# ScalarE in place of SyncE asks for the experts' weights, 0.4 half sequence later in the order

### Which function is being tuned?

```python
x = x + 0.5 * ffn(layernorm(x))
x = x + dilated_attention(layernorm(x))
x = x + 0.5 * ffn(layernorm(x))

# ffn: attention, then the experts
h = layernorm(x + o) * g1 + b1
probs = softmax(h @ wg); topv, topi = top_k(probs, 2)
h1 = gelu(einsum('bsd,edf->ebsf', h, w1) + bb1)
y = einsum('ebsf,efd->ebsd', h1, w2) + bb2
moe = einsum('ebsd,bse->bsd', y, w)
return layernorm(h + moe) * g2 + b2
```

### Which lines change?

The function that asks for a tile's weights moves from SyncE's program to ScalarE's, with the same waits, and its three places in the order grow by 0.4.

```diff
-    "scatter2": 12.578, "scatter3": 13.235, "load_tiles0": 13.754, "load_tiles": 12.816, "load_weights0": 13.277,
-    "load_weights1": 13.29, "load_weights2": 13.802, "turn_tiles0": 14.681, "turn_tiles": 14.346, "first0": 14.982,
+    "scatter2": 12.578, "scatter3": 13.235, "load_tiles0": 13.754, "load_tiles": 12.816, "load_weights0": 13.677,
+    "load_weights1": 13.69, "load_weights2": 14.202, "turn_tiles0": 14.681, "turn_tiles": 14.346, "first0": 14.982,
...
-    "ACT": ("turn", "project", "bias", "exps", "weigh", "merge", "gate", "turn_tiles", "first", "long_turn", "long_scores"),
+    "ACT": ("turn", "project", "bias", "exps", "weigh", "merge", "gate", "turn_tiles", "first", "load_weights", "long_turn",
+            "long_scores"),
...
-    "SP": ("spread", "load_tiles", "load_weights", "store_tiles", "store"),
+    "SP": ("spread", "load_tiles", "store_tiles", "store"),
...
-            def load_weights(s, t):
-                if t == 0:
-                    sp.wait_ge(places_ready, s + 1)
-                if (s, t) == (0, 0):
-                    sp.wait_ge(packed_in, 16 * PACKED)
-                k = tile_no(s, t)
-                if k >= WEIGHTS:
-                    freed(sp, ("second",) + tile_of(k - WEIGHTS))
-                row = sp.value_load(expert_at[0:1, s % 2, t:t + 1], min_val=0, max_val=(E - 1) * P)
-                sp.dma_start(weights[:, k % WEIGHTS, :], packed[bass.ds(row, P), :]
-                             ).then_inc(weights_in[k % WEIGHTS], 16)
...
+            def load_weights(s, t):
+                if t == 0:
+                    sc.wait_ge(places_ready, s + 1)
+                if (s, t) == (0, 0):
+                    sc.wait_ge(packed_in, 16 * PACKED)
+                k = tile_no(s, t)
+                if k >= WEIGHTS:
+                    freed(sc, ("second",) + tile_of(k - WEIGHTS))
+                row = sc.value_load(expert_at[0:1, s % 2, t:t + 1], min_val=0, max_val=(E - 1) * P)
+                sc.dma_start(weights[:, k % WEIGHTS, :], packed[bass.ds(row, P), :]
+                             ).then_inc(weights_in[k % WEIGHTS], 16)
```

More of the change, by code:

```diff
@@ L403, in store @@
                     store_sequence(c, q)
-            pieces = {"spread": spread, "load_tiles": load_tiles, "load_weights": load_weights,
+            pieces = {"spread": spread, "load_tiles": load_tiles,
                       "store_tiles": store_tiles, "store": store}
@@ L750, in _ @@
             pieces = {"turn": turn, "project": project, "bias": bias, "exps": exps, "weigh": weigh, "merge": merge, "gate": gate,
-                      "turn_tiles": turn_tiles, "first": first, "long_turn": long_turn, "long_scores": long_scores}
+                      "turn_tiles": turn_tiles, "first": first, "load_weights": load_weights, "long_turn": long_turn,
+                      "long_scores": long_scores}
             for kind, *at in ORDER["ACT"]:
```

### What did one profiled run look like?

One profiled execution on the slowest core, in us unless ns is written; L12 is line 12 of the kernel. 1 busy time (PEld: TensorE's weight loads), 2 busy tenths in 40 slices (PEclk: granted clock), 3 DMA queues, 4 the chain that ended last, 5 costly groups with the idle time before them and its releaser, 6 DMA issues. The chain is left out here.

```text
span 1051.3 us, 29724 instructions
## 1 busy us (share of the span) xinstructions
PE 938.5 (89%) x10913; PEld 771.1 (73%) x10913; DVE 681.6 (65%) x2458; ACT 668.7 (64%) x1494; POOL 575.7 (55%) x693
## 2 busy tenths in 40 slices
PE   3789998999999999999999999999999989775850
PEld 2566665788787888888887888788888878775850
DVE  6656686556668875898568866887688653521404
ACT  1235334587877787887777787778788777443430
POOL 3224247423767556864766476755675487354314
PEclk9789888899999999999999999999999999897885
DMA  2496013665677566756667566756675766677752
GB/s 71 101 173 171 17 30 101 185 187 133 201 207 197 164 197 189 207 145 190 204 200 192 141 191 175 206 167 196 190 202 151 213 210 198 221 246 251 229 185 50
DMA packets 117239, 181.01 MB, mean 172 GB/s; under 512 B 13128, under 2 KB 80232, under 8 KB 117096
## 3 DMA queue, kind: packets, MB, share of 16 engines
q1 hardware_dynamic: 108904, 162.32, 53.9%
q0 software_dynamic: 8192, 16.79, 5.5%
HBM read 145.10 MB, written 38.68 MB: 175 GB/s over the span
## 5 line engine op out<-in xcount | busy, mean ns | idle before, releaser
L1137 POOL TENSOR_SCALAR_AFFINE_SELECT probs<-probs 128x512 f32<-128x512 f32 x256 | 184.6, 737 | 162.2 <-ACT probs L670 159.2
L670 ACT ACTIVATE probs<-ps_quad 128x768 f32<-128x768 f32 x256 | 193.2, 807 | 94.0 <-PE ps_quad L491 94.0
L708 ACT ACTIVATE act<-ps_ring,weights 128x128 f32<-128x128 f32 x736 | 201.4, 394 | 64.7 <-PE ps_ring L587 64.5
L838 DVE TENSOR_REDUCE shift_cols<-ps_quad 128x2 f32<-128x512 f32 (+3 forms) x256 | 149.8, 585 | 107.7 <-PE ps_quad L472 104.5
L587 PE MATMUL ps_ring<-tile_t,weights 128*128 128x128 f32 x1472 | 194.1, 288 | 19.4 <-DVE tile_y L963 12.7
L587 PEld LDWEIGHTS ps_ring<-tile_t,weights 128*128 128x128 f32 x1472 | 179.0, 199 | 32.3 <-issue 28.8
L596 PE MATMUL ps_ring<-weights,act 128*128 128x128 f32 x1472 | 191.3, 279 | 3.3 <-ACT act L708 2.4
L596 PEld LDWEIGHTS ps_ring<-weights,act 128*128 128x128 f32 x1472 | 178.6, 195 | 4.6 <-ACT act L708 3.2
L1200 POOL DMA_INDIRECT picked<-sorted_outputs,place x128 | 124.5, 973 | 76.7 <-issue 76.6
L1186 POOL DMA_INDIRECT sorted_rows<-h_rows,place x128 | 124.9, 976 | 53.1 <-issue 34.7
L458 PE MATMUL ps_quad<-qk,q_heads 32*128 32x256 f32 (+3 forms) x1024 | 115.5, 398 | 16.8 <-ACT probs L670 11.8
(11 more groups left out here) (141 smaller groups left out, 1426.3 us busy)
## 6 DMA issues: line engine op xcount, KB each, us to landing
weights<-expert_weights SPq DMA_DIRECT2D x184, 578.0 KB, 5.2
tile_rows<-sorted_rows SPq DMA_DIRECT2D x56, 192.0 KB
sorted_outputs<-tile_y SPq DMA_DIRECT2D x56, 192.0 KB, 5.8
query_key_parts<-qk SPq DMA_DIRECT2D x32, 256.0 KB, 5.1
k<-query_key_parts SPq DMA_DIRECT2D x64, 64.0 KB
q<-query_key_parts SPq DMA_DIRECT2D x64, 64.0 KB
sorted_rows<-zeros SPq DMA_DIRECT2D x2, 1472.0 KB, 10.5
xs<-in_L_attn_x SPq DMA_DIRECT2D x32, 64.0 KB, 2.3
```

The costliest lines, as they stand in the source:

```text
L670: sc.activation(probs[:, r % PROBS, 2 * a:2 * a + 2, :], ps_quad[:, 2 * a:2 * a + 2, 0:3 * P], ACT.Exp, scale=HD ** -0.5).then_inc(pair_fr ...
L708: ins = sc.activation(act[:, k % ACTS, f, :], bank(use)[:, f * P:(f + 1) * P], ACT.Gelu_apprx_tanh, bias=weights[:, k % WEIGHTS, 2 * F + f ...
L838: dve.tensor_reduce(shift_cols[:, late, groups], ps_quad[:, groups, 0:split], AX.X, ALU.max)
L1137: pool.affine_select(out=both, in_=both, compare_op=ALU.is_ge, fill=0.0, base=0, pattern=[[0, 2], [0, 2], [1, P]], channel_multiplier=-1). ...
```

### What were the times without the change?

| what | before |
|---|---|
| median of three runs | 1058.46 us (1057.22 to 1058.65) |
| the profiled execution: its time, its span | 1053.1 us, 1051.3 us |
| TensorE busy | 938.5 us, 89% |
| VectorE busy | 681.6 us, 65% |
| ScalarE busy | 668.7 us, 64% |
| GpSimd busy | 575.7 us, 55% |
| mean granted clock of TensorE | 0.944 |
| hardware queues' packets | 162.32 MB, 53.9% of 16 engines' span |

### Did it help?

Run time went up by 1.2%.

| | before | the change |
|---|---|---|
| median of ten runs | 1056.94 us (1050.92 to 1058.69) | 1068.5 us (1065.7 to 1073.59) |
| ratio | 1 | 1.0125, 95% interval 1.0101 to 1.0149, or +13.2 us |
| the profiled execution: its time, its span | 1053.1, 1051.3 us | 1066.95, 1065.2 us |
| TensorE, ScalarE busy | 938.5, 668.7 us | 950.6, 665.6 us |
| mean granted clock of TensorE | 0.944 | 0.945 |

What follows compares the result with a forecast made beforehand. The prediction took TensorE to bound the stage where attention and experts run, with ScalarE having slack. It summed 1058 + 20 (middle) + 6 (end) = 1084 us, range 1061 to 1120.

Steps and rivals of the forecast that it cites:

- What bounds the middle: Stage where attention and experts both run: TensorE sets the time, busy 99.6 of 100 us, ScalarE 78.
- 21 us of slack per 100: ScalarE in the middle: about 21 us per 100 free, much of it short waits for TensorE between exponentials.
- The price of a request: On ScalarE: about 1.1 us each for number load, register work and issue; 22 requests, 24 us per 100.
- The middle, forecast at +20 us: From 175 to 900 us: requests in ScalarE's order cost 20 us, taken as the middle between two cases.
- Two bounds: Middle: 30 to 55 us lost if nothing overlaps ScalarE's work, 5 to 15 us if most register work hides.
- only late exponentials hold TensorE up: Middle, if most register work hides: only exponentials coming late behind a request delay TensorE, 5 to 15 us.
- The end, forecast at +6 us: After 900 us: third requests stand behind the earlier batch's GELUs; eight batches at under 1 us each, 6 us added.
- the 26 us forecast: Whole kernel: predicted loss, 20 us in the middle plus 6 us at the end; chance of slower 0.87.
- gives little: SyncE's freed queue: little gain, since nothing in the steady stage waits for its transfers.
- The strongest way to no loss: ScalarE's queue works ahead, slack hides the 1.1 us, SyncE's stores and tile reads save in the tail: 1055 us.

### Why the prediction missed the size

**What bounds the middle**, the stretch from about 212 to 890 us in which attention and expert tiles run together. It was said that TensorE sets the time there and that ScalarE has 21 us of slack per 100. TensorE does set it: it stayed busy 99.25 us from 400 to 500 us and 98.91 us in the next 100. But the slack, read as an average, does not lie where the requests stand: 147 us of requests went into ScalarE's order, 64 us of them with no activation running. Moving the requests 0.4 half sequence later while leaving them on SyncE changed the middle by -0.7 us of 659.5, so the places are not the cause there.

**The price of a request.** It was read off SyncE's queue as 1.1 us. On ScalarE it is 1.06 us, so this step was right.

**The middle, forecast at +20 us, measured +14.5.** Two bounds had been set, 30 to 55 us if nothing overlaps, 5 to 15 us if most hides behind running activations. The trace shows 147 us of requests in the middle with 64 of them bare, so 56% overlapped, and the result is at the upper end of the second bound. The mechanism was right in the main and the size somewhat too large. This is the main cause of the measured outcome: a request takes 1.06 us of ScalarE's order, where it is not hidden the next activation comes late (0.28 us on average over all activations), and TensorE waits for the result. With the requests left on SyncE, and ScalarE making the same requests for 1 KB each, the middle lost 18.7 us. With the full transfers asked for by ScalarE at constant addresses, so that a request is about 0.4 us, it lost 2.5. One thing in the path was wrong: it was said that only late exponentials hold TensorE up. The largest part, 7.5 of the 14.5 us, stands ahead of the second expert product, which waits for GELUs, and 3.5 us ahead of the scores, whose banks the exponentials free. One part is open: with the requests behind GELUs, so that only 7 us of them were bare, the middle still lost 7.8 us.

**The end, forecast at +6 us, measured about -1 (good to 3).** This is the step that failed, and with the 5.5 us too many in the middle it makes the 26 us forecast about the double of the 13 measured. The reasoning was that the third request of a batch, behind the GELUs of the batch before, comes too late for its tile, at almost 1 us for each of eight batches. It does stand there, as ScalarE's timeline in the change shows:

```profile
1001.29 1.14 ACT L697 ACTIVATE act<-ps_ring,weights 128x128 f32<-128x128 f32 x4 [0.57 <-PE ps_ring L576]
1002.07 0.35 ACTq L710 DMA_DIRECT2D weights<-expert_weights  x1
```

But it cost little or nothing: of the 23 requests of the last set six had under 6.2 us to the first product that needs them, against five before, and the weight loads' unnamed waits there fell from 20.6 to 14.0 us. Asked for later on SyncE, ten of the 23 had so little time, and the kernel lost 7.1 us, all of it outside the middle: the requests stood behind a store that waits for three tiles. On ScalarE they do not stand behind it: in the last set the mean time from a free buffer to its request was 3.6 us, against 5.7 us with the later places on SyncE and 2.9 us in the kernel before. The total less the middle is -1.3 us here and +7.8 us with SyncE as the asker, so at these places the move from SyncE to ScalarE is worth some 9 us outside the middle, give or take 4. That the freed SyncE queue "gives little" was wrong at these places. How the 9 us divide between earlier weights and earlier stores and tile reads on SyncE was not tried, and the part of the last stretch spent at the lower clock differs too (23.9 us in the change's profile, 34.1 with the later places on SyncE).

The section "Issuing engines are not separate DMA queues" of the Trainium skill's page "DMA: Bandwidth & Descriptors" says that transfers started by different engines share the same 16 DMA engines, and that spreading them only saves sequencer time. The first part agrees with the landing times here, 5.2 us before and 5.0 us after. As to the second, the sequencer time that SyncE saves is spent on ScalarE's, 1.06 us a request, and it was this that cost 14.5 us.

**What was not foreseen at all.** The later places looked like a detail. With requests on ScalarE at the old places the kernel took 1177.64 us, 11.4% more than before, because ScalarE then waits for VectorE to free a buffer with the exponentials standing behind it. The change's 0.4 half sequence takes that wait away from the whole middle.

**The strongest way to no loss** was that ScalarE's queue would work ahead of its activations and hide the whole request. It does for a part: a register load of the same number with the same waits, without the issue, cost nothing (-0.1 us of 1057, interval -3.7 to +3.4). For the whole request it does not.

### What carries over to other kernels?

A transfer request whose address comes from a register is a piece of about a microsecond in the order of the engine that makes it; count it like an instruction of that engine, and look at what has just been issued ahead of it and what stands behind it. An engine that computes must not be made to wait for a buffer in its own order: place the request where the buffer has long been free, or leave it with an engine that has nothing else to do. When TensorE's busy share hardly moves, compare the start of the same product in both traces; the lag shows where the time goes when the table of waits does not.

### What did the runs show of the hardware?

- The cost of a request on ScalarE is not proportional. A register load and its check, 0.55 us, cost the middle -0.2 us, an issue at a constant address, about 0.4 us, +2.5 us, and both together, 1.06 us, +14.5 us.
- ScalarE's register load can run under an activation: one began 25 ns after the start of a 0.38 us copy. The next activation still stood 0.72 us idle until the issue was over.
- The issue takes the same time whatever the size: 0.349 us (median) for 578 KB and for 1 KB, in 128 rows each.
- TensorE lost 14.5 us to stalls of mostly under 0.2 us each: only five of the 8,000 gaps of the middle grew by over 0.4 us, 3.1 us in all.
